# Row maxima of the first unit in PSUM, the last block in two pieces, the last output projection started early, and new instruction orders

**Trace summary.** One profiled execution on the slowest core, in us unless ns is written; L12 is line 12 of the kernel. 1 busy time (PEld: TensorE's weight loads), 2 busy tenths in 40 slices (PEclk: granted clock), 3 DMA queues, 4 the chain that ended last, 5 costly groups with the idle time before them and its releaser, 6 DMA issues.

```text
span 247.0 us, 4533 instructions; the slowest of 8 cores (241.8 to 247.0 us)
## 1 busy us (share of the span) xinstructions
PE 221.4 (90%) x1678; PEld 170.1 (69%) x1678; DVE 165.8 (67%) x439; ACT 110.2 (45%) x220; POOL 38.8 (16%) x43
## 2 busy tenths in 40 slices
...
GB/s 111 166 257 306 317 140 234 146 127 266 220 0 3 0 0 132 46 0 37 9 0 4 0 0 7 3 3 0 39 9 21 0 3 0 3 21 0 24 0 21
...
## 3 DMA queue, kind: packets, MB, share of 16 engines
...
## 4 chain that ended last, share of the span: by engine, by line
PE 41%; DVE 22%; issue 10%; DMA 10%; ACT 8%; SPq 6%; POOL 3%; ACTq 0%; POOLq 0%; DVEq 0%
PE GU L1265 13%; PE Y L1285 6%; PE Y L1114 4%; SPq L526 3%; DVE mneg L856 3%; DMA late<-in_w_gu 3%; DMA aug<-rows 3%; PE OD L1216 3%; PE GU L1273 2%; DVE taken L888 2%; PE S L1315 2%; DVE work L949 2%; PE S L1192 2%; ACT kmask L727 2%; DMA taken<-od_sb 2%
## 5 line engine op out<-in xcount | busy, mean ns | idle before, releaser
L1265 PE MATMUL GU<-wgu_h,yT_split 128*128 128x512 f32 (+1 forms) x144 | 53.6, 419 | 0.9 <-DVE yT_split L908 0.5
L1114 PE MATMUL Y<-ones 128*128 128x128 f32 x272 | 40.6, 304 | 1.1 <-DVE ones L774 1.1
L1114 PEld LDWEIGHTS Y<-ones 128*128 128x128 f32 x272 | 36.8, 214 | 3.8 <-issue 1.5
L1285 PE MATMUL Y<-wd,work 128*128 128x256 f32 x136 | 35.0, 388 | 0.1
L1265 PEld LDWEIGHTS GU<-wgu_h,yT_split 128*128 128x128 f32 x144 | 28.0, 197 | 7.9 <-issue 1.5
L647 ACT ACTIVATE E<-S 128x1024 f32<-128x1024 f32 x30 | 29.5, 1025 | 8.7 <-PE S L1192 7.6
L684 ACT ACTIVATE work<-GU 128x256 f32<-128x256 f32 (+1 forms) x36 | 13.4, 372 | 40.7 <-PE GU L1265 40.7
L856 DVE TENSOR_REDUCE mneg<-S 128x4 f32<-128x1024 f32 x23 | 27.5, 1217 | 1.9 <-PE GU L1162 1.2
L933 DVE SCALAR_TENSOR_TENSOR work<-work,GU 128x256 f32<-128x256 f32 (+1 forms) x36 | 14.4, 402 | 21.3 <-ACT work L684 21.0
L1265 PE MATMUL GU<-wgu_l,yT_split 128*128 128x512 f32 (+1 forms) x72 | 28.2, 391 | 0.0
L1285 PEld LDWEIGHTS Y<-wd,work 128*128 128x128 f32 x136 | 24.2, 190 | 4.4 <-ACT work L693 0.7
...
## 6 DMA issues: line engine op xcount, KB each, us to landing
...
```

The lines of the kernel that those rows point to most:

```text
L1114: pe.matmul(idle, ones[:, :], ones[:, :], start=True, stop=True)
L1265: ins = pe.matmul(GU[m % 2][:, 0:width], b[:, c, :], a[:, at:at + width], start=(i == 0), stop=(i == len(parts) - 1))
L1285: ins = pe.matmul(Y[:, 0:L], hT[m % 3][:, i * P:(i + 1) * P], wd[:, e, :], start=(e == 0), stop=(e == NX - 1))
```

**Old kernel.**

| | before |
|---|---|
| time, median of 2 runs | 248.28 us (247.72 to 248.84) |
| profiled execution | 248.76 us |
| its span, slowest core | 247.0 us (cores 241.8 to 247.0) |
| granted clock, by core | 0.965 to 0.986 |
| TensorE busy | 221.4 us (90%) |
| VectorE busy | 165.8 us (67%) |
| ScalarE busy | 110.2 us (45%) |
| GpSimd busy | 38.8 us (16%) |

**Reference program.**

```python
x = x + _L0_xattn_ref(_layernorm(x), ctx_2048, ctx_2048, gamma)      # 8 heads of 8 channels, softmax over 256 columns
x = x + _L0_ffn_ref(_layernorm(x), ...)                              # router, top 4 of 16 experts, one shared expert
x = x + _L1_xattn_ref(_layernorm(x), ctx_2048, ctx_2048, Wq, Wk, Wv, Wo)   # Wo applied to (query - attended)
x = x + _L1_ffn_ref(_layernorm(x), w1, w2, w3)

# the last block
xn = x * rsqrt(mean(x * x) + 1e-6)
xq = clip(round(xn * 127 / max|xn|), -128, 127) / scale              # _act_quant, per row
h  = silu(xq @ w1q.T) * (xq @ w2q.T)                                 # 704 columns
y  = _act_quant(_rmsnorm(h)) @ w3q.T                                 # weights quantised to -1, 0, 1
```

**Change tried.** The negated row maxima of the first unit are written to 32 columns of the PSUM tile OD instead of to SBUF. In the last block the square, the maximum, the quantising, the transposes and the copies are cut in two pieces, for all units; for the last unit TensorE also waits for each piece by itself. The output projection of the last unit is `Wo z` first (step 9, accumulating in Y), then minus the attended part (step 8), in place of one product of the difference. The incoming rows have one semaphore for each of the two operand buffers. All five instruction lists are new: the W items fall from 136 to 24 and from 60 to 14, 1A0 and 2A0 stand ahead of 0U0 on GpSimd, 1A1 ahead of 0H0 on VectorE, and 0E0 behind 2H0 on TensorE, with 2H2 after 0E3.

```diff
     "POOL": """
-    0I0 0A0 0I1 0I2 0I3 0U0 0U1 1A0 2A0 3A0 0U2 0U3 0U4 0U5 0U6 0U7 0U8 0R0 1R0 0C0 2R0 0D2 1C0 0D17 1D2 3R0 2C0
-    1D17 2D2 3C0 2D17 3D2 3D17
+    0I0 0A0 0I1 0I2 1A0 0I3 2A0 0U0 0U1 0U2 0U3 0U4 0U5 0U6 0U7 0U8 3A0 0R0 0C0 1R0 2R0 0D2 1C0 0D17 3R0 2C0 1D2
+    2D2 1D17 3C0 2D17 3D2 3D17
...
     "DVE": """
-    0I0 0A0 0I1 0A2 0A1 0A3 0I4 0O1 1A2 0I2 0H0 0H1 0H2 0H3 0H4 0I3 1A0 0I5 1A1 0H5 1A3 0H6 0H7 2A0 0M0 2A1 3A0
-    2A2 3A2 1H0 1H1 1H2 1H3 2A3 1H4 1H5 0F0 0Q0 0R0 1H6 0R1 1H7 3A1 0R2 2H0 1M0 3A3 2H1 0R4 0R5 2H2 0R6 2H3 0E0
-    0Y0 0E1 0Y1 0E2 0Y2 0S0 0Q3 0Q4 0Q5 0E3 0E4 0Y3 0Y4 2H4 2H5 0E5 2H6 2H7 0Y5 2M0 0E6 0Y6 0E7 0Y7 0E8 0Y8 1F0
...
+    0A0 0I1 0A1 0A2 0I0 0A3 0I4 0O1 1A0 1A2 0I3 0I5 1A1 0H0 1A3 0H1 2A0 0H2 0H3 0H4 0H5 0H6 0H7 0I2 2A2 0M0 2A1
+    3A0 2A3 1H0 1H1 1H2 1H3 0F0 0Q0 0R0 1H4 1H5 0R1 1H6 1H7 0R2 1M0 0R4 2H0 2H1 3A2 0R5 0E0 0R6 0Y0 0E1 0Y1 0S0
+    0Q3 0E2 0Y2 0E3 2H2 2H3 0Y3 2H4 2H5 3A1 0E4 0Y4 2H6 2H7 0E5 3A3 0Y5 2M0 0E6 0Y6 0Q4 0Q5 0E7 0Y7 0E8 0Y8 1F0
...
     "PE": """
-    0W0 0W1 0W2 0W3 0W4 0W5 0W6 0W7 0W8 0W9 0W10 0W11 0W12 0K0 0W13 0W14 0W15 0W16 0W17 0O0 0W18 0W19 0W20 0W21
...
-    0W108 0W109 0W110 0W111 0W112 0W113 0W114 0W115 0W116 0R1 0W117 0W118 2H0 1M0 0W119 0W120 0W121 0W122 0R3
-    0W123 0W124 0W125 0W126 0W127 2H2 0W128 0W129 0W130 0W131 0W132 0W133 0W134 0E0 0E1 0T0 1X0 0W135 0Z0 0E2
-    0T1 1X2 1V0 0T2 0S0 0Z1 1X4 0E3 0E4 0Z2 2H4 1V1 1V2 0T3 0T4 0E5 2H6 0Z3 0Z4 0E6 2M0 0T5 1X6 0Z5 0T6 0E7 2X0
-    1V3 0T7 3K0 0E8 2X2 2V0 0T8 0Z6 2X4 2V1 0Z7 0Z8 2V2 2X6 1R1 2V3 1E0 0C3 1R3 0C4 1T0 1E1 3H0 1Z0 1E2 0C6 0C7
...
-    3W27 3W28 3W29 3W30 3W31 3D11 3W32 3W33 3D12 3D14 3W34 3W35 3W36 3W37 3W38 3W39 3W40 3W41 3W42 3W43 3W44
-    3W45 3W46 3W47 3W48 3W49 3W50 3W51 3W52 3W53 3W54 3W55 3D24 3W56 3W57 3W58 3W59 3D25
+    0K0 0W0 0W1 0O0 0O1 0H0 0C2 0H2 1C2 0H4 0H6 1K0 0W2 0W3 0W4 0W5 0M0 0W6 0X0 0W7 0W8 0W9 0W10 0X2 0V0 0X4 0V1
+    0X6 0W11 0V2 1H0 0V3 1H2 0W12 0G0 0W13 2K0 0W14 1H4 0W15 0W16 0W17 0W18 0W19 0W20 1H6 0W21 0R1 0R3 1M0 2H0
+    0E0 0E1 1X0 0T0 0W22 0W23 0S0 0T1 1X2 1V0 0E2 1X4 0E3 0T2 0Z0 2H2 0Z1 0E4 2H4 0T3 0Z2 0E5 2H6 0Z3 0T4 1V1
+    0E6 2M0 1V2 1X6 0T5 0Z4 0Z5 2X0 1V3 0T6 0E7 2X2 0E8 0T7 2V0 0Z6 2X4 0T8 0Z7 0Z8 2V1 2X6 2V2 0C3 1R1 0C4 1R3
+    2V3 3H0 1E0 1E1 0C6 2C2 1T0 0C7 1E2 1T1 1Z0 1E3 1T2 1Z1 3H2 1E4 1T3 3K0 1E5 0C10 1Z2 3H4 1T4 1Z3 1E6 2R1 1T5
...
+    3W4 3W5 0D25 3C6 3C7 3C9 3C8 1D24 3W6 2D24 3W7 1D25 3W8 3D11 3D12 3D14 2D25 3W9 3W10 3W11 3W12 3W13 3D24
+    3D25
...
                 dve.wait_ge(s1_ready.sem, s1_ready.at(u, k))
-                dst = mneg[:, :, :].rearrange("p c (g s) -> p g c s", g=4)[:, g0:g0 + 2, :, s]
+
+                kept = OD[:, 0:32].rearrange("p (c h) -> p c h", c=2) if u == 0 else mneg
+                dst = kept[:, :, :].rearrange("p c (g s) -> p g c s", g=4)[:, g0:g0 + 2, :, s]
                 dve.tensor_reduce(dst, score_buffer(u, "H", k)[:, :, :].rearrange("p v (c l) -> p v c l", c=2),
                                   AX.X, ALU.max, negate=True).then_inc(s1_read.sem, 1)
                 if k == 7:
                     dve.wait_ge(s1_read.sem, s1_read.at(u, k))
                     if u == 0:
-                        maxima = mneg[:, :, :].rearrange("p c (g s) -> p c g s", g=4)
+                        maxima = kept.rearrange("p c (g s) -> p c g s", g=4)
                         high, low = (mhl_0[:, :, :, 4 * i:4 * i + 4] for i in range(2))
                     else:
...
-                if k == 16:
-                    act.wait_ge(hc_ready.sem, hc_ready.at(u, 1))
-                    act.activation(qv[p], hid[p], ACT.Square, accum_out=rs[p][:, 1, 0:1]).then_inc(ss_ready.sem, 1)
+                if k in (16, 28):
+                    half = int(k == 28)
+                    piece = slice(half * HC, (half + 1) * HC)
+                    act.wait_ge(hc_ready.sem, hc_ready.at(u, half))
+                    act.activation(qv[p][:, piece], hid[p][:, piece], ACT.Square,
+                                   accum_out=rs[p][:, 1, half:half + 1]).then_inc(ss_ready.sem, 1)
                 if k == 24:
-                    act.wait_ge(hbt_ready.sem, hbt_ready.at(u))
-                    src = score_buffer(u, "D", 24)[:, 0, 0:HK * P // 2].bitcast(BF16)
-                    act.copy(hbT[p][0:HR, HK - 1, :], src[0:HR, (HK - 1) * P:HK * P])
-                    act.copy(hbT[p][:, 0:HK - 1, :].rearrange("p a b -> p (a b)"), src[:, 0:(HK - 1) * P])\
-                       .then_inc(hbt_copied.sem, 1)
+                    for i, (a, b) in enumerate(((0, HA), (HA, HK - 1))):
+                        src = score_buffer(u, "D", 24)[:, i, 0:HA * P // 2].bitcast(BF16)
+                        act.wait_ge(hbt_ready.sem, hbt_ready.at(u, i))
+                        if i == 1:
+                            act.copy(hbT[p][0:HR, b, :], src[0:HR, (b - a) * P:(b - a + 1) * P])
+                        act.copy(hbT[p][:, a:b, :].rearrange("p a b -> p (a b)"), src[:, 0:(b - a) * P])\
+                           .then_inc(hbt_copied.sem, 1)
...
-                    dve.tensor_tensor(av[p].rearrange("p (h n) -> p h n", h=NH1),
-                                      srec[p][:, :].unsqueeze(2).to_broadcast([P, NH1, NW]),
-                                      sums[:, :, 0:NW], ALU.mult).then_inc(av_read.sem, 1)
+                    out, each = (av[p].rearrange("p (h n) -> p h n", h=NH1),
+                                 srec[p][:, :].unsqueeze(2).to_broadcast([P, NH1, NW]))
+                    if u < NU - 1:
+                        ins = dve.tensor_tensor(out, each, sums[:, :, 0:NW], ALU.mult)
+                    else:
+                        ins = dve.scalar_tensor_tensor(out, each, -1.0, sums[:, :, 0:NW], ALU.mult, ALU.mult)
+                    ins.then_inc(av_read.sem, 1)
                 if k == 9:
                     dve.wait_ge(av_read.sem, av_read.at(u))
                     dve.tensor_tensor(av[p], z[p][:, :], av[p], ALU.subtract).then_inc(u_ready.sem, 1)
                 if k == 10:
                     dve.wait_ge(o_ready.sem, o_ready.at(u))
-                    dve.tensor_tensor(xr[u][:, :], xr[u][:, :], score_buffer(u, "C", 10)[:, 0, 0:L], ALU.add)\
+                    src = score_buffer(u, "C", 10)[:, 0, 0:L] if u < NU - 1 else Y[:, 0:L]
+                    dve.tensor_tensor(xr[u][:, :], xr[u][:, :], src, ALU.add)\
                        .then_inc(x3_ready.sem, 1)
 
             def column(which, u, i):
                 return rs[u % 2][:, which, i:i + 1]
 
...
                 if k == 16:
+                    dve.wait_ge(hc_ready.sem, hc_ready.at(u, 0))
+                    first_max[u] = magnitude(u, hid[p][:, 0:HC], hid[p][:, HID:HID + 1])
+                if k == 28:
                     dve.wait_ge(hc_ready.sem, hc_ready.at(u, 1))
-                    magnitude(1, u, hid[p])
+                    dve.wait_ge(chain.sem, first_max[u])
+                    last[u] = magnitude(u, hid[p][:, HC:HID + 1], column(1, u, 3))
                 if k == 17:
-                    dve.wait_ge(ss_ready.sem, ss_ready.at(u))
-                    dve.tensor_scalar(column(1, u, 1), column(1, u, 0), 1.0 / HID, RMS_EPS, ALU.mult, ALU.add)\
+                    dve.wait_ge(ss_ready.sem, ss_ready.at(u, 1))
+                    dve.scalar_tensor_tensor(column(1, u, 7), column(1, u, 0), RMS_EPS, column(1, u, 1), ALU.add, ALU.add)\
                        .then_inc(ms_ready.sem, 1)
-                if 18 <= k <= 22:
+                if k in (18, 19, 20, 21, 22, 26, 27):
                     if k == 18:
                         dve.wait_ge(rms_ready.sem, rms_ready.at(u))
-                    quantise(1, u, k - 18, hid[p], HID, hb[p], hb_ready)
+                    piece = slice(HA * P, HID) if k > 22 else slice(0, HA * P)
+                    quantise(1, u, k - 18 if k <= 22 else k - 23, hid[p][:, piece], qv[p][:, piece], hb[p][:, piece],
+                             hb_ready)
                 if k == 23:
                     dve.wait_ge(chain.sem, scaled[u])
...
+                if k == 9:
+                    pe.wait_ge(z_ready.sem, z_ready.at(u))
+                    pe.matmul(Y[:, 0:L], proj[:, 2, :], z[p][:, :], start=True, stop=False)
                 if k == 10:
                     dst = score_turn(u, "C", 10)
                     pe.wait_ge(u_ready.sem, u_ready.at(u))
                     pe.matmul(dst[:, 0, 0:L], proj[:, 2, :], av[p], start=True, stop=True).then_inc(o_ready.sem, 1)
+                if k == 8:
+                    pe.wait_ge(av_read.sem, av_read.at(u))
+                    pe.matmul(Y[:, 0:L], proj[:, 2, :], av[p], start=False, stop=True).then_inc(o_ready.sem, 1)
 
             def last_block(u, k):
...
-                    pe.wait_ge(hb_ready.sem, hb_ready.at(u))
-                    turned = dst[:, 0, 0:HK * P // 2].bitcast(BF16)
+                    if u < NU - 1:
+                        pe.wait_ge(hb_ready.sem, hb_ready.at(u, 1))
+                    for i, chunks in enumerate((range(HA), range(HA, HK))):
```

(104 more changed lines are left out.)

9 lines of the change are left out of this document (4 added, 5 removed).

**Forecast.** Bounds: VectorE's row maxima and inputs early, nearly full TensorE to about 217 us, then one serial chain of unit 3. Sum: -4.3 - 1.9 + 3.0 = -3.2, from 248.3 to 245.1 us, range 239.5 to 251.0.

**After the run.** The kernel now needs 9.0% less time.

The changed kernel takes 226.71 us (median of 11 runs, the kernel before 250.03 in 10 runs beside it); the ratio is 0.910, with an interval of 0.9055 to 0.914. The forecast was 245.1 us with a range of 239.5 to 251.0: the kernel did get faster, as forecast, but by 9% and not by about 1%.

What follows compares the result with a forecast made beforehand.

Steps and rivals of the forecast that it cites:

- VectorE's wait for GpSimd in the middle of unit 0's maxima: Early: taking unit 1's reciprocal root ahead of two weight splits on GpSimd ends VectorE's wait, about 3.5 us gained.
- Fillers and two maxima ahead of the first expert: Before the first expert: these hold TensorE for 3.35 us; going to 0E0 straight after 2H0 gains about 3 us.
- The expert stretch behind them is packed.: From the first expert on: TensorE nearly full, so two thirds of 6.5 us gained early reach the end, minus 4.3.
- The pieces of the last block and the early projection: At the end: halved, overlapped quantising gives about 1.5 us and the early projection 0.4, together minus 1.9.
- The clock: Fewer fillers leave TensorE cold, about twice as slow: plus 2.5 us at the end, 0.5 in the first phase.
- the 2.5 forecast for the end: Last chain: with 44 fillers gone before the last transposes, 6 us of TensorE work runs partly cold, plus 2.5 us.
- The maxima in PSUM: Early, unit 0's row maxima: their new home in PSUM was counted as zero.

**Why the prediction was wrong.**

The main cause of the result is the new instruction lists, together with the few fillers (the matmuls of ones whose result nothing reads) that they were made for. With all code edits and the old lists the kernel took 248.68 us, 1.0014 of before; with the changed lists it took 226.71 us, 0.910. With only the lists behind the first expert new it took 234.26 us, 0.942. The lists ahead of it give the rest, and only with few fillers: with 129 fillers instead of 24 in the part up to the first expert, all else as changed, the kernel took 239.9 us. The new lists without the code edits were not run.

Point by point:

- **VectorE's wait for GpSimd in the middle of unit 0's maxima, forecast 3.5 us.** The mechanism was right, the size and the place in the sum were not. VectorE's wait was 2.75 us on the slowest core. Unit 1's reciprocal root comes at 12.8 us instead of 23.0, and VectorE no longer waits for it. But the last of unit 0's row maxima ends at 27.2 us instead of 27.7, as the new TensorE list puts the second attention's projections of units 0 and 1 between the maxima (2.04 and 2.07 us each). The rows suggest that the gain is that these projections no longer stand behind the maxima. The sum that closes unit 0's attention comes at 50.6 us instead of 54.4 (medians of the cores); as four other kernels whose early lists are the old ones, or nearly so, have it at 52.8 to 53.4, the gain there is 2 to 4 us.
- **Fillers and two maxima ahead of the first expert, forecast 3 us.** The first expert comes 8.9 us earlier, and these items did hold it in part, but moving them carries nothing further on. With the third pair of unit 2's maxima moved behind the first expert and 12 fillers left out, in the old lists, the first expert was 5.5 us earlier and the kernel took 1.011 of before. With the later lists new, the same move brought the expert 3.5 us forward and unit 1's attention not at all. The mark that carries through is unit 1's attention, 7.5 us earlier than in the trace before and 4.4 us earlier than with only the later lists new; ahead of it, unit 1's row maxima were sent at 58.7 instead of 62.8 us and its exponentials' scores began at 62.8 instead of 70.4 (medians of the cores). Which single item brings this was not found: no single move that was tried brought it.
- **"The expert stretch behind them is packed."** This is the step that failed. TensorE's busy share is 90%, but the stretch was not packed. The forecast let two thirds of the early gain through it and gave the stretch itself nothing. It gave 11 us: from unit 1's attention to unit 3's it took 75.4 us before and 64.2 after, and 65.1 with only the later lists new. The clock is the smaller part of it: with all edits and the old lists, one core whose clock stayed at 1.00 took 73.7 us, still 9.5 more than 64.2, and the seven whose clock fell took 74.7 to 76.9. On the slowest cores, up to the end of unit 3's experts, 6.6 of the 11.6 us gained are idle time of TensorE that is gone (9.3 to 2.7 us), 1.7 us is work of the last block that now runs after it, 0.7 us fillers. The other 2.6 us is a remainder; 0.9 of it is seen in one place, where four score matmuls took 1.98 us at half clock after a 2.57 us wait, against 1.08 at full clock. These shares are read from the two traces; none was taken away by itself on the chip.
- **The pieces of the last block and the early projection, forecast 1.9 us.** In the old lists they gave nothing: 27.3 us from unit 3's experts to the end against 27.1. The 2.6 us that this end is shorter by comes only with the new lists; in the three traces with the later lists new and other lists or fillers ahead it was 24.2 to 24.7 us. Part of it may be the edits in the new order, which no run separates.
- **The clock, forecast plus 3.0 us.** The forecast counted records, two to a filler: 14 and 44 of them are 7 and 22 fillers, at 0.48 and 0.23 us each; the factor of two between the levels stands. As a price of taking the fillers out of the old lists, 3.0 us was too small: that cost 8 us (1.032), with the last products at 1.55 us instead of 0.92. In the changed kernel the same last products take 1.60 us on the slowest core, so 0.7 us of the 2.5 forecast for the end is seen there. In the early part the price had the wrong sign. At a granted clock of 0.64 and 0.67 from 20 to 60 us the changed kernel is faster than with the fillers back at 0.91 and 0.95, because with them fillers stood in front of work that was ready. At the head of the list 13 of them waited for the tile of ones, and VectorE's copy of the first operand rows came 5 us later (15.8 against 10.7 us). Further on 18 fillers take 5.91 us while the router's input had been there for 5 us. The Trainium skill, "PSUM — Partial Sum Buffer", section "Engine vs sequencer instructions", states that matmuls start and complete in program order; the trace with the fillers back agrees, with the transposes starting at 63.57 us for an input whose writing began at 58.3.
- **The maxima in PSUM, forecast zero.** Right, as far as the rows show: one reduction takes 1.22 us into SBUF and 1.22 us into PSUM, while GpSimd splits weights beside it. The Trainium skill, "SBUF — State Buffer", section "Who interferes with whom", lets only a VectorE instruction with two SBUF inputs or in a two-port mode contend with GpSimd; the reduction reads PSUM, and the rows agree (1206 to 1226 ns in all 32 before).

The reductions after, in the summary of that line (count, then shortest, median and longest in ns, first and last start):

```profile
L863 DVE TENSOR_REDUCE mneg<-S x20: 1215/1217/1226, 44.4 to 128.1; 128x4 f32<-128x1024 f32 x20
L863 DVE TENSOR_REDUCE OD<-S x7: 1218/1223/1233, 15.0 to 26.0; 128x4 f32<-128x1024 f32 x7
```
